# Laying 16 of 64 columns of the stacked products onto their neighbours with an adding DMA

### What is the reference?

```python
e = stack([tbl_f[ids[:, f]] for f in range(32)], axis=1)        # 512 x 32 x 64
z = einsum('bne,hne,bnh->bn', e[:, ROW], kernel, e[:, COL])     # 512 x 496
h = concatenate([z, dense_ctx], axis=1)                         # 512 x 512
h = maximum(h @ W_top1 + b_top1, 0)
h = maximum(h @ W_top2 + b_top2, 0)
y = h @ W_top3
```

### Which lines change?

For five of the eight blocks, GpSimd issues a DMA once the block is complete. It adds the last 16 of the 64 columns of `stack` onto the 16 columns next to them, and TensorE then sums 48 columns. The last part of the sum waits for that DMA. In tiles 1 to 3 the parts of the sums, and the turn `t3`, stand after other pieces than they did.

```diff
@@ -38,6 +38,11 @@
 STACKED = [[0, 1], [0, 1], [0, 1], [0, 1]]
 
 
+
+FOLD = 16
+FOLDED = {(1, 0): 5, (1, 1): 25, (2, 0): 15, (2, 1): 32, (3, 0): 32}
+
+
 REDUCER = [
     "..V...V...VVVVVV..V...V...VVVVVV",
     "..V...V...VVVVVV..V...V...VVVVVV",
@@ -58,21 +63,21 @@
 TENSOR_STEPS = [
     {3: "t1", 8: "t2", 10: "s0", 13: "s0 s0 s0", 16: "t3", 23: "r2", 25: "+t0", 27: "+t1", 28: "s1",
      29: "s1", 31: "s1 s1"},
-    {5: "-r3", 6: "-w0 -w1", 7: "t2", 10: "-w2", 11: "-w3 s0", 14: "s0", 15: "s0 s0", 18: "t3", 21: "r2",
-     22: "+t0", 24: "+t1", 28: "s1", 31: "s1 s1 s1"},
-    {5: "-r3", 6: "-w0 -w1", 7: "t2", 10: "-w2", 11: "-w3 s0", 14: "s0", 15: "s0 s0", 18: "t3", 21: "r2",
-     22: "+t0", 24: "+t1", 28: "s1", 31: "s1 s1 s1"},
-    {5: "-r3 -w0 -w1", 7: "t2", 8: "-w2", 10: "-w3", 12: "s0", 15: "s0 s0 s0", 18: "t3", 24: "r2",
+    {5: "-r3", 6: "-w0 -w1", 7: "t2", 10: "-w2", 11: "-w3", 12: "t3", 14: "s0", 15: "s0", 18: "s0", 21: "r2",
+     22: "+t0", 24: "+t1", 28: "s1", 29: "s1", 31: "s1"},
+    {5: "-r3", 6: "-w0 -w1", 7: "t2", 10: "-w2", 11: "-w3", 12: "t3", 14: "s0", 15: "s0", 18: "s0", 21: "r2",
+     22: "+t0", 24: "+t1", 28: "s1", 29: "s1", 31: "s1"},
+    {5: "-r3 -w0 -w1", 7: "t2", 8: "-w2", 10: "-w3", 11: "t3", 12: "s0", 15: "s0", 18: "s0", 24: "r2",
      31: "s1 s1 s1 s1"},
 ]
 SCALAR_STEPS = [
     {0: "c0 c1 c2", 1: "c3", 3: "t1", 4: "c4 c5", 7: "t2 c6", 13: "c7", 14: "s0", 17: "t3", 18: "c8",
      21: "c9 r2 +c0", 23: "+c1", 24: "+c2", 26: "+t0 +c3 +t1", 28: "+c4", 29: "s1"},
-    {2: "c5 -r3 -w1", 6: "t2", 8: "-w2 c6 -w3 c7 c8 c9", 13: "s0", 14: "t3", 18: "+c0 r2", 20: "+t0",
+    {2: "c5 -r3 -w1", 6: "t2", 8: "-w2 c6 -w3 c7 c8 c9", 11: "t3", 16: "s0", 18: "+c0 r2", 20: "+t0",
      22: "+c1", 23: "+c2", 26: "+c3 +t1", 30: "s1", 31: "+c4"},
-    {2: "c5 -r3 -w1", 6: "t2", 8: "-w2 c6 -w3 c7 c8 c9", 13: "s0", 14: "t3", 18: "+c0 r2", 20: "+t0",
+    {2: "c5 -r3 -w1", 6: "t2", 8: "-w2 c6 -w3 c7 c8 c9", 11: "t3", 16: "s0", 18: "+c0 r2", 20: "+t0",
      22: "+c1", 23: "+c2", 26: "+c3 +t1", 30: "s1", 31: "+c4"},
-    {0: "-r3 c5", 4: "-w1", 6: "t2", 7: "-w2 -w3 c6", 8: "c7", 10: "c8", 13: "s0", 15: "t3", 17: "c9",
+    {0: "-r3 c5", 4: "-w1", 6: "t2", 7: "-w2 -w3 c6", 8: "c7", 10: "c8 t3", 16: "s0", 17: "c9",
      21: "r2", 30: "s1"},
 ]
 
@@ -235,6 +240,7 @@
         gfinal_done = sem("gfinal_done")
         pad_done = sem("pad_done")
         laid_done = sem("laid_done")
+        fold_done = sem("fold_done")
         tail_mm = sem("tail_mm")
         tail_act = sem("tail_act")
         tail_dve = sem("tail_dve")
@@ -324,12 +330,23 @@
                     steps[0] += 1
                     w //= 2
 
+            def fold(t, c):
+                pool.wait_ge(mult_done, t * NP + max(ORDER.index(piece) for piece in BLOCKS[c]) + 1)
+                pool.dma_start(stack[:, EMB - 2 * FOLD:EMB - FOLD, :].rearrange("p e n -> p (e n)"),
+                               stack[:, EMB - FOLD:, :].rearrange("p e n -> p (e n)"),
+                               accum_op=ALU.add).then_inc(fold_done, 16)
+
             pool.wait_ge(ids_here, 16)
             for t in range(TILES):
                 for f in range(FIELDS):
                     gather(t, f)
+                    for c in range(2):
+                        if FOLDED.get((t - 1, c)) == f:
+                            fold(t - 1, c)
                 if "G" in REDUCER[t]:
                     assert t == LAST
+            fold(2, 1)
+            fold(3, 0)
             for k in range(NP):
                 if REDUCER[LAST][k] == "G":
                     halve(LAST, k)
@@ -548,12 +565,15 @@
                         pe.wait_ge(z_free, z_place["s", t, c])
                     pe.wait_ge(q_free, q_place["s", t, c])
                     pe.wait_ge(mult_done, t * NP + max(ORDER.index(piece) for piece in BLOCKS[c]) + 1)
-                for e in range(part * EMB // parts, (part + 1) * EMB // parts):
+                columns = EMB - FOLD if (t, c) in FOLDED else EMB
+                if columns < EMB and part == parts - 1:
+                    pe.wait_ge(fold_done, 16 * (list(FOLDED).index((t, c)) + 1))
+                for e in range(part * columns // parts, (part + 1) * columns // parts):
                     for half, bank in enumerate((ps_z, ps_q)):
                         on = slice(64 * half, 64 * half + 64)
                         last = pe.matmul(bank[:, 0:64], stack[on, e, :], ident[on, on], is_transpose=True,
-                                         start=(e == 0), stop=(e == EMB - 1))
-                        if e == EMB - 1:
+                                         start=(e == 0), stop=(e == columns - 1))
+                        if e == columns - 1:
                             last.then_inc(q_full if half else z_full, 1)
 
             def turn_rows(t, c):
```

### What did one profiled run look like?

How to read it: one execution, slowest core, us unless ns; L and a number is a source line. 1 busy time by engine, 2 the same in 40 slices (tenths; PEclk the granted TensorE clock), 3 DMA queues, 4 the chain that set the end, 5 groups by cost and what they waited for, 6 DMA issues and landing times.

```text
span 234.4 us, 5693 instructions
## 1 busy us (share of the span) xinstructions
PE 194.6 (83%) x1816; PEld 111.4 (48%) x1816; DVE 173.6 (74%) x195; ACT 175.6 (75%) x1228; POOL 125.1 (53%) x141
## 2 busy tenths in 40 slices
PE   0008568978999799998999999998998999989976
PEld 0004123643366266563475556742572755723764
DVE  0000739789997948699899957898999579999901
ACT  2004245799999926999999376999997469999982
POOL 4777777777777777777774777777100000000600
PEclk9999979999999999999999999999999999999999
DMA  5999691111131111113110111311000000000000
GB/s 182 399 387 383 219 329 35 30 28 29 27 115 28 24 31 28 25 40 101 29 27 20 28 27 27 116 28 24 14 3 1 1 0 3 4 0 0 4 0 3
DMA packets 8159, 16.40 MB, mean 70 GB/s; under 512 B 3009, under 2 KB 3265, under 8 KB 8002
## 3 DMA queue, kind: packets, MB, share of 16 engines
q1 hardware_dynamic: 4034, 11.84, 13.7%
q0 software_dynamic: 4096, 4.20, 9.0%
HBM read 14.06 MB, written 0.00 MB: 60 GB/s over the span
## 4 chain that ended last, share of the span: by engine, by line
PE 52%; ACT 23%; issue 8%; POOL 6%; DVE 6%; DMA 3%; DVEq 0%; ACTq 0%
PE ps_t L539 29%; ACT ring L393 19%; POOL emb L311 6%; PE ps_q L572 5%; PE ps_z L554 5%; PE ps_q L554 4%; DVE stack L471 3%; PE ps_q L524 3%; PE ps_q L581 3%; DMA emb<-tbl,ids_sb 2%; DVE z L488 2%; ACT laid_emb L359 1%; DVE ring L479 1%; ACT h_t L367 1%; DMA ids_sb<-ids 1%
## 5 line engine op out<-in xcount | busy, mean ns | idle before, releaser
L311 POOL DMA_INDIRECT emb<-tbl,ids_sb x128 | 121.0, 945 | 43.4 <-issue 38.4
L539 PE MATMUL ps_t<-k_sb,qt 64*128 64x512 f32 (+1 forms) x512 | 128.9, 620 | 8.1 <-ACT qt L341 5.9
L393 ACT ACTIVATE ring<-ring 128x64 f32<-128x64 f32 x559 | 133.3, 244 | 2.5 <-DVE ring L479 2.5
L393 ACT ACTIVATION_READ_ACCUMULATOR ring<-ring 128x1 f32 x559 | 105.9, 190 | 0.0
L471 DVE TENSOR_TENSOR stack<-ps_t,laid_emb 128x1024 f32<-128x1024 f32 x64 | 76.7, 1216 | 38.6 <-ACT laid_emb L359 23.2
L479 DVE TENSOR_TENSOR ring<-ps_t,emb 128x1024 f32<-128x1024 f32 (+1 forms) x64 | 73.0, 1148 | 12.1 <-PE ps_t L539 10.2
L539 PEld LDWEIGHTS ps_t<-k_sb,qt 64*128 64x128 f32 x512 | 46.7, 192 | 59.4 <-issue 47.8
L554 PEld LDWEIGHTS ps_z<-ident,stack 64*128 64x128 f32 x512 | 34.6, 140 | 9.5 <-issue 7.5
L554 PE MATMUL ps_z<-ident,stack 64*128 64x64 f32 x512 | 35.2, 223 | 2.0 <-DVE stack L471 1.2
L554 PE MATMUL ps_q<-ident,stack 64*128 64x64 f32 x512 | 35.2, 223 | 0.0
L554 PEld LDWEIGHTS ps_q<-ident,stack 64*128 64x128 f32 x512 | 34.6, 140 | 0.5 <-issue 0.5
(11 more groups left out here) (36 smaller groups left out, 35.1 us busy)
## 6 DMA issues: line engine op xcount, KB each, us to landing
k_sb<-k_in SPq DMA_DIRECT2D x11, 512.0 KB, 8.5
emb<-tbl,ids_sb POOLq DMA_INDIRECT x128, 2.5
emb<-emb SPq DMA_DIRECT2D x4, 480.0 KB, 3.2
k_sb<-k_in SPq DMA_DIRECT2D x3, 448.0 KB, 16.4
w_sb<-w SPq DMA_DIRECT2D x1, 1024.0 KB
k_sb<-k_in SPq DMA_DIRECT2D x2, 480.0 KB, 13.1
w_sb<-w SPq DMA_DIRECT2D x1, 512.0 KB
ids_sb<-ids SPq DMA_DIRECT2D x1, 64.0 KB, 2.0
```

The source lines that it names most:

```text
L311: pool.indirect_dma_start(emb[:, t % 2, f, :], None, tables[f], bass.IndirectOffsetOnAxis(ap=ids_sb[:, t, f:f + 1], axis=0),).then_inc(emb ...
L393: last = act.activation(src, src, ACT.Copy, accum_out=z[:, t % 2, col:col + 1])
L539: last = pe.matmul(ps_t[:, n % SLOTS, half * BANK:half * BANK + w], qt[on, t % 2, s * P:(s + 1) * P], k_sb[on, kcol[piece]:kcol[piece] + w ...
```

### How long did it take before?

| | before |
|---|---|
| median of 3 runs | 238.19 us (238.18 to 238.25) |
| profiled execution, its own time | 236.24 us |
| its span in the trace | 234.4 us |
| TensorE (matmul) busy | 194.6 us, 83% |
| ScalarE busy | 175.6 us, 75% |
| VectorE busy | 173.6 us, 74% |
| GpSimd busy | 125.1 us, 53% |
| chain that ended last | PE 52%, ACT 23%, issue 8%, POOL 6%, DVE 6%, DMA 3% |

### Did it help?

Slower: a run takes 2.7% more time than it did.

The changed kernel takes 243.96 us (median of four runs) against 238.22 us before: a ratio of 1.0271, with a 95% interval of 1.0206 to 1.0336. It is slower by 2.7%. The profiled execution took 243.36 us with a span of 241.6 us, where the span was 234.4 us before.

What follows compares the result with a forecast made beforehand. VectorE and ScalarE were taken to bound the stretches where the sums stand, so TensorE's relief buys little: 238.2 - 1.2 (relief) + 0.8 (order) = 237.8 us, range 236.3 to 240.6.

Steps and rivals of the forecast that it cites:

- It just fits: Block 1's fold, end of tile: 1,024 KB lands in 4.8 us, within some 6.5 us left before the next tile's first product.
- The other side: Adding reads the destination too: fold about 7.7 us plus 1 us issue, block 1's sum 2 us late, near 241 us; slower 0.32.
- The order: Block 0's last part behind piece 18 makes piece 16's product wait: net delay 0.4 us a tile, 0.8 in all.
- The relief: Fewer columns for TensorE where tile 1's sums stand: 0.6 us at most in each of tiles 1 and 2, 1.2 us.
- The bound: Second part of tile 1: VectorE busy 27.39 and ScalarE 27.36 of 28 us, leaving 0.6 us at most from relieving TensorE.
- The sum: Whole kernel: 238.2 us, less 1.2 for relief, plus 0.8 for the delay, makes 237.8 us.

### Why was the prediction wrong?

The main cause of the slowdown is the landing of the adding DMA. It lands 7.1 to 8.6 us after its issue, 8.2 at the median, and for block 1 of tile 1 TensorE is through with all its other work 3.2 us before that. Taking only the DMAs and their wait out of the changed kernel brought the ratio to the kernel before from 1.0271 to 1.0121, and making them plain copies, with the same bytes and the same wait, brought it to 1.0131. What is left without the DMAs, 1.2%, is the new order of steps, less what the 48 columns save.

- **"It just fits": the step that failed.** The prediction put 4.8 us for the fold (the adding DMA) of block 1 into a gap of 6.5 us between the block's last product and the last part of its sum, by the rate at which plain copies landed, and so put the wait for it at nothing. Adding took 8.2 us. The plain copy of the same bytes held the chain for 6.2 us, so 1.4 us of the miss is the plain transfer and 2.0 us the adding. The last product of the block ended at 117.6 us, GpSimd, in the middle of a gather, came to the DMA at 118.1, and the data came at 126.3: 8.7 us went by, where TensorE was ready at 123.2, after 5.5 us. Price by the stretches of the traces with and without the DMAs: 3.9 us in tile 1 and 1.6 us in tile 2, 5.5 us where the prediction had nothing. The two ratios put it lower, at 1.5%, some 3.6 us; in the profiled run without the DMAs the granted clock was 0.83 between 50 and 60 us, ahead of tile 1, where it was 1.00 in the changed kernel, and the stretches leave that out.
- **The other side was named, with nearly its size.** It gave 7.7 us plus 1 us of issue if adding doubles the part that grows with size, about 2 us late in two tiles, some 241 us, outside the range that the prediction then stated; 2.2 us in two tiles on top of its 237.8 would make 242.2. The mechanism was the one that came; what it lacked was the price of the order (below) and the clock. Behind the wait of tile 1 the granted clock averaged 0.63 over 3.4 us, and the same work from the landing to the next tile's first product took 3.35 us, where it took 2.28 us at the end of tile 2 at a clock of 1.00: some 1.1 of the 3.9 us is the clock, and the rest the wait.
- **The order, put at 0.4 us in each of two tiles.** The last part of block 0's sum stands behind piece 18, and the product of piece 16, the first of block 1, waits for it. With the 48 columns and the new order but no DMA, piece 16 waited 2.5 us; against the old order with 48 columns this cost 1.3 us in each of tiles 1 and 2, and against the kernel before 1.6 us in tile 3, 4.2 us in place of 0.8. The reason, three pieces of matmuls between the parts, was right; tile 3 was left out and the size was a third.
- **The relief, put at 0.6 us at most in each of two tiles.** The 48 columns alone, in the old order, saved 1.1 us in each. The bound was read from a stretch, 97.5 to 125.5 us, whose edges cut off two waits of VectorE for TensorE, 1.16 us just ahead of it and 0.35 us just behind it. With the 48 columns alone these fell to 0.92 us and to none, about 0.6 of the 1.1 us; inside the stretch a wait of 0.56 us fell to 0.29. That 5.5 us of matmuls are worth little was right. That they are worth nothing in tile 3 is not shown, as in the run with the 48 columns alone the granted clock fell to 0.94 there.
- **The sum.** Relief -2.2, order +4.2, landing +5.5 us make 7.5; tile 1 began 0.3 us earlier; the span grew by 7.2. The three don't add in another sequence: with the DMAs in place, putting the last part of block 0 back to its old place gained nothing (ratio 1.0349): GpSimd came to the DMA no earlier (118.15 us), so the landing still set the end of tile 1, and the clock behind the longer wait was lower (0.50 for 4 us). With block 1's DMAs away the same move gained 1.4 us in tile 1 (63.10 to 61.70 us), and lost 1.0 us in tile 2, where block 0's own DMA, issued at its place among GpSimd's gathers, then came too late.

The Trainium skill, "DMA: Bandwidth & Descriptors", section "Rules for kernel authors", states that an accumulating DMA reads its destination and writes it later. The runs fit this, though they do not show the reading itself: at 84 to 91% busy engines the adding DMA moved 160 to 184 GB/s, and the plain copy 268 GB/s at 77%. The same page, section "Anatomy of one DMA — SWDGE (gpsimd) path", fits a DMA as 2.0 us plus bytes over 436,000 per us, which makes an estimate of 4.4 us for 1,048,576 bytes; the plain copy held the chain for 6.2 us here, and the measurement decides.

### What carries over to other kernels?

Before work is moved from an engine to a DMA, set the time from the last producer to the first need against the measured landing of that kind of DMA: a plain copy's rate does not stand for an adding one, and an engine's place in GpSimd's sequence of gathers sets when it can be issued at all. Read the worth of a relieved engine from the waits of the others for it, wait by wait, not from the idle share of a stretch whose edges may cut them off. Where a landing pins the end of a stage, other gains ahead of it are not seen until it is gone.

### What did the runs show of the hardware?

- An adding DMA of 1,024 KB within SBUF landed in 7.1 to 8.8 us over the four kernels that had it, and took GpSimd 0.97 us to issue; the copy of the same bytes took 0.57 us to issue. Per busy share of the DMA engines the copy moved 268 / 0.77 = 348 GB/s and the add 160 / 0.84 = 190 to 184 / 0.91 = 202, a little over half. The queue's totals say the same: for the same 9.45 MB, GpSimd's queue held 19.8% of the 16 engines' span with five adds and 14.2% with five copies, where its gathers alone held 8.4%.
- TensorE's clock fell behind most of the waits for the DMA. After 3.2 us in which TensorE waited, the granted clock averaged 0.63 over the next 3.4 us; after 4.4 us of waiting (the kernel with the last part of block 0's sum put back early) it was 0.50 for 4 us, which is 1.2 GHz, the lower of its two levels. A wait of 1.9 us at the end of tile 2 left it at 1.00, but in the kernel with that part put back a wait of 2.0 us at the same place was followed by 0.64 and 0.51 over two stretches of 2 us. The same work, from the landing to the next tile's first product, took 2.3 us at 1.00, 3.35 us at 0.63 and 3.9 us at 0.50.
